# Eight-image transformer tower: the last image's second attention by fp32 row groups and thirds

### What does this kernel compute?

```python
    qkv = xf @ Wqkv.T + bqkv + delta            # delta: top-2 of 8 experts of rank 16
    q, k, v = ...                               # (b, 12, 197, 16)
    attn = softmax(einsum('bhsd,bhtd->bhst', q, k) * SCALE, axis=-1)
    out = einsum('bhst,bhtd->bhsd', attn, v)
    return out @ Wproj.T + bproj                # added to h by the caller
```

### Which lines change?

For image 7 alone the steps from the split to `heads2` are replaced. `k_moved` shuffles k from the upper to the lower 16 rows of each group of 32, `q_rows` and `k_rows` copy q and k to SBUF in fp32 (their other 16 rows zeroed by a scale; three of those rows of k set to one by a bias); no bf16 pieces and no DRAM. `mxr_*` and `str_*` are fp32 matmuls on 32 rows per head, four heads in the four row groups. The maxima go into rows 16 to 18 of each group by `mtr` and are subtracted from q by `q_shifted`. The values product and the division go by thirds (four heads each), the projection accumulates over thirds, each with a wait of its own. For this layout the columns of the qkv weights are ordered by head with q and k side by side for all images, and the stack in SBUF alternates query and key. The pooled tiles are 5 deep in place of 6. PLAN and SLOTS are new for all steps.

```diff
+    "high2": (10049, 12584, 16700, 18845, 22149, 24587, 26844, None),
+    "q_rows": (None, None, None, None, None, None, None, 29118),
...
+    "k_moved": (None, None, None, None, None, None, None, 28925),
+    "middle2": (10327, 12800, 16862, 19035, 22311, 24787, 27063, None),
+    "k_rows": (None, None, None, None, None, None, None, 29016),
...
+    "mxr_0": (None, None, None, None, None, None, None, 30010),
...
+    "av_third_0": (None, None, None, None, None, None, None, 31518),
+    "av_third_1": (None, None, None, None, None, None, None, 31593),
+    "av_third_2": (None, None, None, None, None, None, None, 31178),
...
+    "heads_third_0": (None, None, None, None, None, None, None, 31927),
+    "heads_third_1": (None, None, None, None, None, None, None, 32004),
+    "heads_third_2": (None, None, None, None, None, None, None, 31625),
+    "out2": (16069, 18082, 23042, 25418, 27901, 30680, 31322, 32046),
...
-H1_DEPTH, PT_DEPTH = 4, 6
+H1_DEPTH, PT_DEPTH = 4, 5
...
+        q_rows = sb("q_rows", [128, MB, T])
+        k_rows = sb("k_rows", [128, MB, T])
+        row_max = sb("row_max", [128, 2, HG, RG])
+        row_kind = sb("row_kind", [128, 1 + MB])
...
-                return w[rows, 0:2 * D].rearrange("p (m s d) -> p s m d", m=MB, s=2)[:, third]
-            return w[rows, 2 * D:3 * D].rearrange("p (m d) -> p m d", m=MB)
+                return w[rows, 0:2 * D].rearrange("p (h s d) -> p s h d", h=H, s=2)[:, third]
+            return w[rows, 2 * D:3 * D].rearrange("p (h d) -> p h d", h=H)
...
-                        j0, j1 = QH * sides[0], QH * (sides[-1] + 1)
-                        sp.dma_start(stack[i % 2][DH * b:DH * b + DH, j0:j1].rearrange("d j m t -> d j (m t)"),
-                                     kept[piece, DH * j0:DH * j1].rearrange("(j d) x -> d j x", d=DH)).then_inc(signal, 16)
+                        picked = slice(None) if len(sides) == 2 else slice(sides[0], None, 2)
+                        sp.dma_start(stack[i % 2][DH * b:DH * b + DH, picked].rearrange("d j m t -> d j (m t)"),
+                                     kept[piece].rearrange("(j d) x -> d j x", d=DH)[:, picked]).then_inc(signal, 16)
...
                 elif step == "out2":
+                    if ("heads2", i) not in VALUE:
+                        claim(i, "out2")
+                        pe.wait_ge(act_done, at(0, "turned_p", "pads"))
+                        for t in range(3):
+                            pe.wait_ge(dve_done, at(i, f"heads_third_{t}"))
+                            for tt in range(2):
+                                ins = pe.matmul(place("out2", i)[:, SL * tt:SL * tt + D], o_t[1][i % 2][:, t, 128 * tt:128 * tt + 128],
+                                                wp2[:, t, :], start=(t == 0 and tt == 0), stop=(t == 2 and tt == 1))
+                        ins.then_inc(pe_done, 1)
+                        continue
                     claim(i, "out2", after=("heads2",))
                     pe.wait_ge(act_done, at(0, "turned_p", "pads"))
                     for tt in range(2):
                         for t in range(3):
                             ins = pe.matmul(place("out2", i)[:, SL * tt:SL * tt + D], o_t[1][i % 2][:, t, 128 * tt:128 * tt + 128],
                                             wp2[:, t, :], start=(t == 0), stop=(t == 2))
+                    ins.then_inc(pe_done, 1)
+                elif step in ("mxr_0", "mxr_1", "mxr_2"):
+                    claim(i, step, after=("q_rows", "k_rows"))
+                    groups = {"mxr_0": ((0, T0, 0), (0, T0, 1)), "mxr_1": ((T0, T, 0), (T0, T, 1)), "mxr_2": ((0, T0, 2), (T0, T, 2))}[step]
+                    for x, (q0, q1, t) in enumerate(groups):
+                        for j in range(HG):
+                            rows = slice(RG * j, RG * j + RG)
+                            ins = pe.matmul(by_group(step, i, q1 - q0)[:, j, SL * x:SL * x + T], q_rows[rows, t, q0:q1], k_rows[rows, t, :],
+                                            start=True, stop=True)
+                    ins.then_inc(pe_done, 1)
+                elif step == "mtr":
+                    claim(i, "mtr", after=("maxr_0", "maxr_1", "maxr_2"))
+                    for t, (a, b) in enumerate(((0, T0), (T0, T))):
+                        ins = pe.transpose(place("mtr", i)[:, a:b], row_max[0:b - a, t].rearrange("p j c -> p (j c)"), ident[0:b - a, 0:b - a])
+                    ins.then_inc(pe_done, 1)
+                elif step in ("str_0", "str_1", "str_2"):
+                    claim(i, step, after=("q_shifted",))
+                    groups = {"str_0": ((0, T0, 0), (0, T0, 1)), "str_1": ((T0, T, 0), (T0, T, 1)), "str_2": ((0, T0, 2), (T0, T, 2))}[step]
+                    for x, (k0, k1, t) in enumerate(groups):
+                        for j in range(HG):
+                            rows = slice(RG * j, RG * j + RG)
+                            ins = pe.matmul(by_group(step, i, k1 - k0)[:, j, SL * x:SL * x + T], k_rows[rows, t, k0:k1], q_rows[rows, t, :],
+                                            start=True, stop=True)
                     ins.then_inc(pe_done, 1)
...
+                elif step in ("av_third_0", "av_third_1", "av_third_2"):
+                    t = int(step[9])
+                    claim(i, step, after=("probsr_2", "values2") if t == 2 else ("probsr_0", "probsr_1", "values2"))
+                    values(i, 1, step, (t,))
...
+                elif step == "q_rows":
+                    act.wait_ge(pe_done, max(at(i, "qk2"), last_at(i, *SCORES[2])))
+                    act.wait_ge(dve_done, max(at(0, "kinds"), at(i, "k_moved")))
+                    act.activation(q_rows[:], tiles("qk2", i)[:, 0:MB, 0:T], ACT.Copy, scale=row_kind[:, 0:1]).then_inc(act_done, 1)
+                elif step == "k_rows":
+                    act.wait_ge(dve_done, at(i, "k_moved"))
+                    act.wait_ge(pe_done, last_at(i, *SCORES[2]))
+                    for t in range(MB):
+                        ins = act.activation(k_rows[:, t, :], rest[:, t, :], ACT.Identity, scale=row_kind[:, 0:1], bias=row_kind[:, 1 + t:2 + t])
+                    ins.then_inc(act_done, 1)
+                elif step == "probsr_0":
+                    act.wait_ge(pe_done, max(at(i, "str_0"), last_at(i, "av2")))
+                    if i == 0:
+                        act.wait_ge(pe_done, at(0, "turn_p", "turn_b"))
+                    act.activation(p0[1][:, 0:2 * HG, :].rearrange("p (t j) q -> p j t q", j=HG),
+                                   by_group("str_0", i).rearrange("p j (t q) -> p j t q", t=2)[:, :, :, 0:T],
+                                   ACT.Exp, scale=SC2).then_inc(act_done, 1)
+                elif step == "probsr_1":
+                    act.wait_ge(pe_done, max(at(i, "str_1"), last_at(i, "av2")))
+                    if i == 0:
+                        act.wait_ge(dve_done, at(0, "tails"))
+                    act.activation(p1[1][0:T1, 0:2 * HG, :].rearrange("p (t j) q -> p j t q", j=HG),
+                                   by_group("str_1", i, T1).rearrange("p j (t q) -> p j t q", t=2)[:, :, :, 0:T],
+                                   ACT.Exp, scale=SC2).then_inc(act_done, 1)
+                elif step == "probsr_2":
+                    act.wait_ge(pe_done, max(at(i, "str_2"), last_at(i, "av2")))
+                    if i == 0:
+                        act.wait_ge(dve_done, at(0, "tails"))
+                        act.wait_ge(pe_done, at(0, "turn_p", "turn_b"))
+                    act.activation(p0[1][:, 2 * HG:H, :], by_group("str_2", i)[:, :, 0:T], ACT.Exp, scale=SC2)
+                    act.activation(p1[1][0:T1, 2 * HG:H, :], by_group("str_2", i, T1)[:, :, SL:SL + T], ACT.Exp, scale=SC2).then_inc(act_done, 1)
+                elif step in ("taken_third_0", "taken_third_1", "taken_third_2"):
+                    t = int(step[12])
+                    act.wait_ge(pe_done, at(i, f"av_third_{t}"))
+                    act.wait_ge(dve_done, at(i, before=("heads2",), depth=2))
+                    copy(taken[1][i % 2][:, t, :], place(f"av_third_{t}", i)[:, 0:T])
+                elif step in ("log_third_0", "log_third_1", "log_third_2"):
+                    t = int(step[10])
+                    act.wait_ge(dve_done, at(i, f"den_third_{t}"))
+                    act.activation(inv[1][i % 2][:, t, :], den[1][i % 2][:, t, :], ACT.Ln).then_inc(act_done, 1)
+                elif step in ("inverse_third_0", "inverse_third_1", "inverse_third_2"):
+                    t = int(step[14])
+                    act.wait_ge(act_done, at(i, f"log_third_{t}"))
+                    act.activation(inv[1][i % 2][:, t, :], inv[1][i % 2][:, t, :], ACT.Exp, scale=-1.0).then_inc(act_done, 1)
...
+                elif step == "kinds":
+                    dve.wait_ge(const_ready, 1)
+                    by_row = ident[:].rearrange("p (g r) -> p r g", g=HG)
+                    dve.tensor_reduce(row_kind[:, 0:1], by_row[:, 0:DH, :], AX.XY, ALU.add)
```

(200 more changed lines are left out.)

95 lines of the change are left out of this document (50 added, 45 removed), and 274 rows, old and new, of tables (PLAN, SLOTS, STEPS).

### What does the profiler show before the change?

How to read it: one execution, slowest core, us unless ns; L and a number is a source line. 1 busy time by engine, 2 the same in 40 slices (tenths; PEclk the granted TensorE clock), 3 DMA queues, 4 the chain that set the end, 5 groups by cost and what they waited for, 6 DMA issues and landing times.

```text
span 341.0 us, 7675 instructions; the slowest of 8 cores (336.9 to 341.0 us)
## 1 busy us (share of the span) xinstructions
PE 285.1 (84%) x2960; PEld 221.0 (65%) x2960; DVE 222.0 (65%) x441; ACT 178.2 (52%) x292; POOL 96.4 (28%) x141
## 2 busy tenths in 40 slices
PE   2649897898799999979899999799999797778744
PEld 0227654675568767667787876677878686656634
DVE  5443675779597659588835769758865685475531
ACT  7396104302153355485757444958657946655840
POOL 6611467787577601401001030110101001010000
PEclk9999995858599999999999999999999999999995
DMA  5989776845842700700017135007004408270000
GB/s 148 259 161 305 213 229 195 235 131 167 227 128 88 123 20 20 125 20 2 2 37 126 37 71 94 2 19 138 26 2 81 99 12 134 54 134 11 18 20 18
DMA packets 18168, 33.50 MB, mean 98 GB/s; under 512 B 2751, under 2 KB 15252, under 8 KB 18132
## 3 DMA queue, kind: packets, MB, share of 16 engines
q1 hardware_dynamic: 18132, 33.01, 40.8%
HBM read 28.15 MB, written 4.84 MB: 97 GB/s over the span
## 4 chain that ended last, share of the span: by engine, by line
PE 55%; ACT 15%; issue 9%; POOL 9%; DVE 7%; DMA 3%; SPq 1%; DVEq 0%; POOLq 0%; ACTq 0%
PE banks L1195 6%; PE banks L1120 5%; ACT stack L1206 5%; PE banks L1040 5%; PE banks L894 4%; PE banks L873 4%; PE banks L846 4%; PE banks L858 4%; PE banks L1083 3%; DMA xs<-in_x_dram 3%; PE banks L897 3%; POOL xs L749 3%; PE banks L878 3%; POOL xs L734 2%; PE banks L862 2%
## 5 line engine op out<-in xcount | busy, mean ns | idle before, releaser
L1465 DVE TENSOR_REDUCE part<-xs 112x14 f32<-112x896 f32 (+1 forms) x24 | 31.3, 1312 | 15.1 <-DMA xs<-in_x_dram 8.0
L833 PE MATMUL banks<-stack 128*69 128x197 bf16 (+1 forms) x192 | 23.0, 251 | 10.5 <-ACT stack L1206 6.9
L846 PE MATMUL banks<-stack 96*69 96x197 bf16 (+1 forms) x192 | 23.1, 251 | 5.8 <-DVE mx L1535 1.5
L833 PEld LDWEIGHTS banks<-stack 128*69 128x69 bf16 (+1 forms) x192 | 15.4, 105 | 16.2 <-ACT stack L1206 9.2
L894 PE MATMUL banks<-p,va 128*32 128x197 f32 x384 | 25.1, 344 | 0.3 <-ACT keys L1206 0.3
L858 PE MATMUL banks<-keys,ptn 32*69 32x197 f32 (+1 forms) x384 | 22.7, 359 | 1.9 <-ACT keys L1206 0.6
L739 POOL TENSOR_TENSOR pieces<-rest,pieces 128x591 bf16<-128x591 f32 x8 | 10.5, 1317 | 48.5 <-ACT pieces L1206 48.5
L1040 PE MATMUL banks<-wp,o_t 128*128 128x192 f32 x96 | 19.2, 355 | 5.7 <-issue 5.6
L1206 ACT ACTIVATE taken<-banks 128x591 f32<-128x591 f32 x16 | 10.6, 664 | 24.7 <-PE banks L897 22.1
L846 PEld LDWEIGHTS banks<-stack 96*69 96x69 bf16 (+1 forms) x192 | 15.7, 105 | 11.3 <-DVE mx L1535 1.9
L793 POOL TENSOR_TENSOR o_t<-o_t,low 32x197 f32<-32x197 f32 x8 | 5.5, 683 | 59.3 <-DVE o_t L1572 53.8
(11 more groups left out here) (233 smaller groups left out, 721.2 us busy)
## 6 DMA issues: line engine op xcount, KB each, us to landing
xs<-in_x_dram SPq DMA_DIRECT2D x24, 784.0 KB, 5.9
stack<-kept SPq DMA_DIRECT2D x64, 73.9 KB, 4.0
kept<-pieces SPq DMA_DIRECT2D x24, 147.8 KB, 2.8
stack<-kept SPq DMA_DIRECT2D x16, 147.8 KB, 4.3
out_dram<-y SPq DMA_DIRECT2D x8, 96.0 KB
p<-in_L_ffn_Wqkv_dram SPq DMA_DIRECT2D x1, 432.0 KB
out_dram<-y SPq DMA_DIRECT2D x8, 51.8 KB
p<-in_L_attn_w_attn_dram SPq DMA_DIRECT2D x1, 288.0 KB
```

What stands on the lines that cost most here:

```text
L833: ins = pe.matmul(place(step, i)[0:k1 - k0, SL * x:SL * x + T], key(i, h, 128)[:, k0:k1], query(i, h, 128)[:, queries:T], start=True, stop ...
L846: ins = pe.matmul(place(step, i)[0:q1 - q0, SL * x:SL * x + T], query(i, h, GR)[:, q0:q1], key(i, h, GR)[:, 0:T], start=True, stop=True)
L1465: return dve.tensor_reduce(part[i % 2][:, t, :], x_buffer(i, t)[:, 0:rows * IMG].rearrange("p (r j w) -> p j r w", r=rows, w=P), AX.XY, AL ...
```

### How long did it take before?

| what | value |
|---|---|
| time, median of 3 runs | 343.24 us (342.06 to 343.25) |
| the profiled execution's own time | 342.81 us |
| its span on the slowest core (core 2) | 341.0 us |
| spans of all cores | 336.9 to 341.0 us |
| granted TensorE clock, core 2 / other cores | 0.946 / 0.946 to 0.964 |
| busy share PE / DVE / ACT / POOL | 84% / 65% / 52% / 28% |
| share of the ending chain PE / ACT / issue / DVE | 55% / 15% / 9% / 7% |
| HBM read / written | 28.15 / 4.84 MB |

### What was expected?

In the last 47 us image 7's dependent chain, with only image 6 to fill its gaps, was taken as the bound. Finish 5.5 plus scores 3 gave 8.5 us: 343.2 to about 334.8; predicted 335 us, range 329.5 to 340.

### Did it help?

The edit saved 2.6% of the run time.

| what | before | changed |
|---|---|---|
| time, median of 4 runs each | 342.65 us | 334.80 us |
| ratio, 95% interval | | 0.9737 (0.9708 to 0.9766), about 9.0 us less |
| span of the slowest core in the profile | 341.0 us | 330.6 us |
| spans of all cores | 336.9 to 341.0 us | 327.7 to 330.6 us |
| busy share PE / DVE / ACT / POOL | 84 / 65 / 52 / 28% | 85 / 68 / 54 / 28% |

Runs in which cores were slower at a lower clock, such as the changed kernel's one of 361.05 us, are in the medians given here but left out of the ratios.

The account below looks back on a forecast made before the run.

Parts of the forecast that it names:

- The stretch of the last two images is bound by the chain: Last 47 us: TensorE no longer bounds alone; image 7 passes one dependent chain with only image 6 to fill gaps.
- The finish shrinks from 9.7 us: End of image 7, by thirds: 9.7 us from values product copy through projection become about 4, a gain of 5.5 us.
- of the projection only four matmuls follow: Image 7's final projection: only four of twelve matmuls remain after the last third, taking 0.7 to 1.4 us.
- The division of the last thirds: Image 7's finish: about 2.3 us for the last third, plus 0.5 us because two thirds become ready together.
- The scores start some 10 us sooner: Image 7's raw scores, before at 308.9 us, may start some 10 us sooner; winnable TensorE idle time 2.5 to 3.5 us.
- The 10 us window: The stretch 300 to 310 us, shared with image 6: TensorE busy for 6.65 us, ACT for 8.22.
- 2.5 us of work off ScalarE: Image 7's new score path: its steps take about 2.5 us of work off ACT net.
- The fp32 row groups cost TensorE what the bf16 stack did: Image 7's scores: fp32 row-group matmuls should cost TensorE about what the stacked bf16 ones did.
- The new order of everything else may move it by 2 us either way: All other steps: reordering may shift the time 2 us either way, with no term for it in the traces.
- The way to the other side: TensorE-bound middle: new order, banks and shallower pooled buffer cost some 10 us, ending at 345 us; slower given 0.05.
- one shuffle and four short copies: Image 7's new path of q and k, replacing the split and DRAM read-back: about 2.5 us.

Follow-up runs that it names:

- The merged order that was tried: Changed kernel's order and banks for images 0 to 6, image 7's second attention as in the kernel before, merged by sort key; 359.35 us, ratio 1.0474.

### Why was the prediction right, and where a term was off?

Forecast were 335 us and a sum of 8.5 us; the change brought 9.0 us by the ratio (334.8 us median). **The main cause: TensorE stands still less behind the seventh image's qk2, 10.6 us in place of 19.0 on one core of like clock, which is 8.4 of that core's 9.2 us.** About 4.5 to 5 us of the gain is the finish by thirds, and about 4.5 us the earlier scores of image 7 together with the new order that gives them their places.

- *The stretch of the last two images is bound by the chain and not by TensorE.* Right. Up to the seventh `qk2` TensorE's idle time is 38.3 us in both kernels; behind it, it falls by 5.4 us before the last values product is copied and by 3.0 us after.
- *The finish shrinks from 9.7 us (last copy to residual add) to about 4, a gain of 5.5.* The mechanism was right, the term mis-sized: the changed kernel takes 6.1 us. The failed step is "of the projection only four matmuls follow": twelve do, for 3.62 us, because the projection waits for the thirds in the order 0, 1, 2 while they become ready in the order 2, 0, 1. With that order alone corrected the finish takes 4.0 us and the kernel 333.2 us. The clock is the larger part of the 2.1 us that this wins: behind the gap of 2.55 us it fell on seven of eight cores, and on the one where it did not the twelve matmuls took 2.19 us and the finish 4.7. The division of the last thirds, estimated at 2.3 us plus 0.5, takes 3.0 us (320.9 to 323.9). Put alone on the kernel before, with the projection in the order of readiness, the thirds gave 4.8 us (338.65 us); taken out of the changed kernel they cost about 4.5 (338.82 us).
- *The scores start some 10 us sooner, but give back only TensorE's idle time there, 2.5 to 3.5 us.* Counted from image 7's own `qk2` the start was right: 7.9 us after it and not 17.7, 9.8 sooner. But that `qk2` stands 5.1 us later behind the seventh image's in the new order (19.95 us in place of 14.85 on core 3), so counted from the seventh image's `qk2` the scores start 4.8 us sooner. The size was low: 5.4 us of idle time went in that stretch, some 4.0 of it with the scores and order alone, and these without the thirds gave 4.5 us (338.82 against 343.23 us). The 10 us window behind the estimate of 2.5 to 3.5 us is only a part of the stretch. The estimate also took 2.5 us of work off ScalarE; on core 3 it is 1.3 us (178.1 to 176.8). Too low here and too high in the finish nearly cancel in the sum, and that is luck.
- *The fp32 row groups cost TensorE what the bf16 stack did.* About right: eight such matmuls are 16 instructions in 0.95 us, 0.12 us for each matmul, and eight bf16 ones take 0.85 to 0.87 us.
- *The new order of everything else may move it by 2 us either way.* Ahead of the seventh `qk2` it moved nothing that the idle time shows. Behind it this step failed, as the prediction gave the score gain to the shorter path and held the order for a side matter: with the three maxima steps of image 7 moved behind image 6's values product (and with them one step's banks and the place of image 7's `v2`), the kernel took 341.7 us, 7 us more than as changed; with only the DRAM round trip of image 7's q and k put back it took 342.0 us. Each costs more than the whole 4.5 us, because TensorE's idle time behind the seventh `qk2` is back at about 16 us and its clock falls in the gaps; with the round trip TensorE stood still for 6.9 us ahead of the maxima and its clock was at 0.50 behind that gap. And the fp32 scores put in the old places made the kernel before slower (352.15 against 343.25 us). So the gain of the scores is neither "less work" nor "no DRAM" alone: without DRAM the operands are ready 6.2 us after image 7's `qk2` starts, where before the last read-back was issued 15.1 us after it, and the new order uses that to put image 7's maxima into the waits of image 6's softmax.
- *The way to the other side, 345 us by waits in the middle,* did not come: the middle is unchanged.

What stays open: what the new order of images 0 to 6 is worth with the old scores in a well-made order. The merged order that was tried took 359.35 us and had waits of its own. So the 4.5 us are shown for scores and order together, and their split is not.

### What carries over to other kernels?

At the end of a kernel, where nothing is left to overlap with, split the last dependent chain by the unit that the next engine accumulates, and let the consumer wait for the parts in the order in which they become ready: the wrong order of three waits cost 2.1 us of the finish, some 0.7 of it by matmuls that could have run earlier and some 1.4 by a clock that fell in the longer gap. A shorter path to operands is worth what the order of work does with it; the same fp32 path gained 4.5 us with an order made for it and lost 9 us in the old places. Account for such a change by the idle time of the main engine between marks and not by the start of a step, which moves with the order.

### What did the runs show of the hardware?

The clock falls in a gap of TensorE at another moment on each core, in one and the same run. In the kernel with image 7's three maxima steps moved late the projection follows a gap of 2.55 us on both core 1 and core 4. Windows of the gap and of the projection, core 1:

```profile
329.00:331.10 2.10, 0.00 (x0) 0.00 (x0) 1.75 (x7) 1.25 (x4) 0.00 (x0) 1.00 0.23 70
331.10:333.40 2.30, 2.19 (x12) 1.92 (x12) 0.57 (x3) 0.00 (x0) 0.00 (x0) 1.00 0.00 0
```

and core 4:

```profile
328.00:330.10 2.10, 0.00 (x0) 0.00 (x0) 1.75 (x7) 1.25 (x4) 0.00 (x0) 1.00 0.23 72
330.10:334.10 4.00, 3.85 (x12) 3.58 (x12) 0.61 (x3) 0.00 (x0) 0.00 (x0) 0.57 0.00 0
```

Twelve matmuls take 2.19 us at a granted clock of 1.00 (2.4 GHz) and 3.85 us at 0.57, mostly the lower level of 1.2 GHz. The Trainium skill ("TensorE: Matmul & The Clock Gate", Part 1: The HAM clock gate) says that the monitor's window runs freely and knows only the two levels; by that rule the same gap may or may not lower the clock, and the two cores agree with it. In the changed kernel the same gap was followed by the lower clock on seven cores of eight. Since the slowest of eight cores sets the time, a burst behind such a gap is better priced at the lower level; that is my inference, no run isolates it.

The prediction put the new path of image 7's q and k at one shuffle and four short copies, about 2.5 us; it took 2.95 us (294.61 to 297.56). Three copies of 197 columns took 1.44 us where one of 591 columns took 0.74 us. The first have a scale and a bias from a column in SBUF, the second only a scale. The Trainium skill ("ScalarE: Activation LUTs", What ACT_TABLE_LOAD costs) puts a fixed cost on each activation and a further one on each such operand; the 0.54 us of one 197-column copy agree in kind. The four copies were in all 2.2 us of ACT.
